# Merging the routing stage and the experts' stage of a mixture-of-experts kernel into one

**Profiler page.** One profiled execution on the slowest core, in us unless ns is written; L12 is line 12 of the kernel. 1 busy time (PEld: TensorE's weight loads), 2 busy tenths in 40 slices (PEclk: granted clock), 3 DMA queues, 4 the chain that ended last, 5 costly groups with the idle time before them and its releaser, 6 DMA issues.

```text
span 682.7 us, 10666 instructions
## 1 busy us (share of the span) xinstructions
PE 593.4 (87%) x3636; PEld 465.2 (68%) x3636; DVE 415.3 (61%) x783; ACT 301.9 (44%) x494; POOL 166.8 (24%) x242
## 2 busy tenths in 40 slices
PE   3779999856776658858999999999999999999995
PEld 1568777642343337636888888888888888888884
DVE  3737887756999966864445545544555454545543
ACT  3556666444999835632322232232232333322232
POOL 3627575727677726100000000000000000000000
PEclk9979999797899956968999999999999999999999
DMA  9400000010000007743221223121133112241221
GB/s 245 177 2 1 2 2 1 2 35 30 1 0 1 1 0 259 217 95 103 68 70 63 61 63 124 61 69 71 63 92 92 61 62 67 66 127 63 61 61 46
DMA packets 37354, 45.92 MB, mean 67 GB/s; under 512 B 10640, under 2 KB 24608, under 8 KB 37184
## 3 DMA queue, kind: packets, MB, share of 16 engines
q1 hardware_dynamic: 34224, 41.19, 20.2%
q0 software_dynamic: 1008, 3.67, 1.6%
q10 hardware_dynamic: 2080, 0.52, 0.4%
HBM read 41.04 MB, written 4.33 MB: 66 GB/s over the span
## 4 chain that ended last, share of the span: by engine, by line
PE 53%; DVE 1%; ACT 0%; issue 0%; DVEq 0%
PE psG L1434 6%; PE psU L1434 6%; PE psU L1436 6%; PE psU L1435 6%; PE psY L1447 6%; PE psG L1436 6%; PE psG L1435 6%; PE psY L1450 6%; PE psY L1449 6%; PE psT L1460 1%; DVE x_tok L1538 0%; ACT x_tok L1502 0%; DVE act_lo L1531 0%; DVE x_tok L1529 0%; DVE x_tok L1525 0%; ACT act_hi L1496 0%
## 5 line engine op out<-in xcount | busy, mean ns | idle before, releaser
L1496 ACT ACTIVATE act_hi<-x_tok 128x512 fp32r<-128x512 f32 x88 | 55.6, 631 | 197.5 <-DVE x_tok L1529 197.5
L1525 DVE TENSOR_TENSOR x_tok<-psU,x_tok 128x512 f32<-128x512 f32 x88 | 60.9, 692 | 109.0 <-PE psU L1436 109.0
L1531 DVE TENSOR_TENSOR act_lo<-x_tok,act_hi 128x512 fp32r<-128x512 f32 x88 | 61.0, 693 | 63.8 <-ACT act_hi L1496 63.8
L1490 ACT ACTIVATE x_tok<-psG 128x512 f32<-128x512 f32 x88 | 52.6, 598 | 48.0 <-PE psG L1436 48.0
L1434 PE MATMUL psG<-h3T_hi,wg_lo 128*128 (+1 forms) x176 | 69.4, 394 | 2.2 <-PEq L1135 2.2
L1447 PE MATMUL psY<-act_hi,wd_lo 128*128 128x512 f32 x176 | 68.9, 392 | 1.6 <-DVE act_lo L1531 1.6
L1412 POOL DMA_DIRECT2D out_dram<-x_tok x3 | 2.3, 775 | 276.1 <-DVE x_tok L1538 276.1
L1434 PE MATMUL psU<-h3T_hi,wu_lo 128*128 (+1 forms) x176 | 69.0, 392 | 0.0
L1436 PE MATMUL psU<-h3T_hi,wu_hi 128*128 (+1 forms) x176 | 69.0, 392 | 0.0
L1435 PE MATMUL psU<-h3T_lo,wu_hi 128*128 (+1 forms) x176 | 68.9, 392 | 0.0
L1435 PE MATMUL psG<-h3T_lo,wg_hi 128*128 (+1 forms) x176 | 68.7, 390 | 0.0
(11 more groups left out here) (222 smaller groups left out, 1180.4 us busy)
## 6 DMA issues: line engine op xcount, KB each, us to landing
cw_rows<-cw_spill SPq DMA_DIRECT2D x80, 128.0 KB, 2.9
cw_rows<-cw_spill SPq DMA_DIRECT2D x16, 224.0 KB, 2.8
cw_rows<-cw_spill SPq DMA_DIRECT2D x16, 192.0 KB, 2.8
w_stage<-in_L_ffn_w_gate_dram SPq DMA_DIRECT2D x11, 256.0 KB, 4.1
w_stage<-in_L_ffn_w_up_dram SPq DMA_DIRECT2D x11, 256.0 KB, 3.4
cw_rows<-cw_spill SPq DMA_DIRECT2D x16, 160.0 KB, 2.6
wg_nat<-in_L_attn_w_gate_dram SPq DMA_DIRECT2D x1, 2048.0 KB, 9.0
x_spill<-x_tok SPq DMA_DIRECT2D x1, 2048.0 KB, 7.6
```

The source lines that it names most:

```text
L1490: nc.scalar.activation(a[s % 2][:, :], psG[s % 2][:, :], ACT.Silu).then_inc(s_silu, 1)
L1496: nc.scalar.activation(a_hi[s % 2][:, :], a[s % 2][:, :], ACT.Copy).then_inc(s_hi, 1)
L1525: nc.vector.tensor_tensor(a[s % 2][:, :], psU[s % 2][:, :], a[s % 2][:, :], ALU.mult).then_inc(s_t, 1)
L1531: nc.vector.tensor_tensor(a_lo[s % 2][:, :], a[s % 2][:, :], a_hi[s % 2][:, :].bitcast(F32), ALU.subtract).then_inc(s_lo, 1)
```

**Starting point.**

| what | us |
|---|---|
| median of three runs | 680.45 |
| lowest and highest | 678.64, 683.94 |
| the profiled execution | 684.22 |
| its span, first to last instruction | 682.7 |
| routing stage | 256.3 to about 309 |
| first token group, from its first matmul to that of the next group | 309.95 to 400.28 |

**Computes.**

```python
logits = h @ gate_w.T
scores = softmax(logits)
topk_w, topk_idx = top_k(scores, 6)
cw = zeros((T, 16)); cw[t, topk_idx] += topk_w
for e in range(16):
    g = h @ w_gate[e].T
    u = h @ w_up[e].T
    out = silu(g) * u @ w_down[e].T
    y = y + cw[:, e:e+1] * out
x = x + y
```

**Modification.**

`route_stage` and `experts_stage` become one function, `moe_stage`, with one block.

- **Order of units.** `W_UNITS` now goes by pair of slices: gate, up and down of pair 0, then of pair 1, and so on. `psW` has two banks in place of three.
- **Routing.** The nine passes keep their steps, but only six units (0 to 5, slices 0 to 3) stand in them, one each in passes 0, 1, 2, 4, 5 and 7. Rows of pairs 0 and 1 go into the `cw_rows` buffers, those of pairs 2 to 7 are written over x, after the spill of x to DRAM. `front(0, 0)` stands in pass 3.
- **The choice in two parts.** Tiles 0 to 3 (group 0) are done within passes 2 to 5, their shares turned, copied and stored in pass 6. Tiles 4 to 15: the maxima and the Exp come after the last pass, the softmax in slice 3 of group 0, `max` in slice 5, `match_replace` in slice 7. Their shares are turned and copied in slices 9, 11 and 13 and stored by SP in slices 11, 13 and 15.
- **Group 0.** The other 27 units: two in each even slice from 2 on, one in each odd slice, for the pair of slices after. PE's order is back(s-2), front(s), units. The table of Silu is loaded once the second Exp is done.
- **SP** issues the rows of shares, the unit loads and the stores in one order.
- Groups 1 to 3 keep their order.

```diff
-W_UNITS = [(m, j) for m in range(3) for j in range(NCH // 2)]
+W_UNITS = [(m, j) for j in range(NCH // 2) for m in range(3)]
...
+CW_AFTER = {4: 0, 17: 1, 20: 2, 23: 3}
+
+
+def moe_stage(nc, k):
...
+        psG = [b.ps(f"psG{n}", [P, GT]) for n in range(2)]
+        psU = [b.ps(f"psU{n}", [P, GT]) for n in range(2)]
+        psY = b.ps("psY", [P, DC, GT])
+        psT = b.ps("psT", [P, 2, D])
+        psAux = b.ps("psAux", [P, 2, D])
+        psW = [psAux, psT]
...
+        START_UNIT = {0: 0, 1: 1, 2: 2, 4: 3, 5: 4, 7: 5}
...
+        def turn_units(s):
+
+            if s < 2:
+                return []
+            j = s // 2 + 1
+            if j == NCH // 2:
+                return []
+            return [3 * j, 3 * j + 1] if s % 2 == 0 else [3 * j + 2]
...
+                sp.dma_start(k.x2_dram, k.x[:, :, :]).then_inc(k.x2_spilled, 16)
+                for u in range(5):
+                    next_unit(u + W_RING)
+                store_shares(0)
+                sp.wait_ge(k.cw_stored[0], 16)
+                for s in range(NCH):
+                    expert_weights(0, s)
+                    if s == 1:
+                        next_unit(5 + W_RING)
+                    if s > 2:
+                        for u in turn_units(s - 1):
+                            next_unit(u + W_RING)
+                    if s in (11, 13, 15):
+                        store_shares(s // 2 - 4)
...
                 def unit(u):
                     m, j = W_UNITS[u]
                     pe.wait_ge(k.w_loaded[u % W_RING], landed[u])
-                    if u >= 3:
-                        pe.wait_ge(s_wlo, u - 2)
+                    if u >= 2:
+                        pe.wait_ge(s_wlo, u - 1)
+                    if u - 1 in CW_AFTER:
+                        pe.wait_ge(s_cwTsb[CW_AFTER[u - 1]], 1)
...
+                for i in range(NP + 1):
+                    if i in START_UNIT:
+                        unit(START_UNIT[i])
+                    if i < NP:
+                        rows(i)
+                    if i > 0:
+                        logits(i - 1)
+                    if i == 3:
+                        pe.wait_ge(s_wlo, 2)
+                        front(0, 0)
+                    if i == 6:
+                        shares(4)
+                    if i > 0:
+                        logits_out(i - 1)
+                pe.wait_ge(s_lgsb, NP)
+                front(0, 1)
+                for s in range(2, NCH):
+                    back(s - 2, s - 2, 0)
+                    if s % 2 == 0:
+                        pe.wait_ge(s_wlo, 3 * (s // 2) + 2)
+                    front(0, s)
+                    for u in turn_units(s):
+                        unit(u)
+                        if u in CW_AFTER:
+                            shares(u)
+                    pe.wait_ge(s_wlo, 3 * ((s - 1) // 2) + 3)
+                back(LAST - 1, LAST - 1, 0)
...
+                exponentials(1, tiles, NT)
+                nc.scalar.preload_act_table(ACT.Silu)
+                act.wait_ge(k.x2_spilled, 16)
+                silu(0, 0)
+                silu(1, 1)
+                high(0, 0)
+                high(1, 1)
+                for s in range(2, NCH):
+                    silu(s, s)
+                    for u in turn_units(s)[0:1]:
+                        high_weights(u)
+                    high(s, s)
+                    for u in turn_units(s)[1:]:
+                        high_weights(u)
...
+                dve.wait_ge(s_lgsb, NP)
+                maxima(late)
+                for s in range(2):
+                    product(s, s)
+                for s in range(2):
+                    shared(0, s)
+                for s in range(2):
+                    low(s, s)
+                for s in range(2, NCH):
+                    product(s, s)
+                    shared(0, s)
+                    low(s, s)
+                    for u in turn_units(s):
+                        low_weights(u)
+                    if s == 3:
+                        softmax(late, 1)
+                    if s == 5:
+                        largest(late)
+                    if s == 7:
+                        chosen(late)
```

More of the change, by code:

```diff
@@ L1105, in route_stage @@
         top = b.sb("top", [P, NT, 8])
[L1106 to L1115, removed]
@@ L1122, in route_stage @@
-        s_cwTsb = [b.sem(f"r_cwTsb{half}") for half in range(2)]
+        (s_lgT, s_lgTsb, s_lg, s_lgsb, s_ex, s_step, s_share, s_cwT, s_wT, s_whi, s_wlo) = (
+            b.sem("r_" + n) for n in (
+                "lgTd", "lgTsb", "lg", "lgsb", "exd", "step", "shared", "cwTd", "wT", "whi", "wlo"))
+        s_cwTsb = [b.sem(f"r_cwTsb{n}") for n in range(NG)]
+        s_cw = [b.sem(f"e_cw{n}") for n in range(2)]
+        (s_gate, s_up, s_silu, s_t, s_a, s_ahi, s_alo, s_down, s_ysb, s_T, s_out, s_res) = (
+            b.sem("e_" + n) for n in ("gate", "up", "silu", "t", "a", "ahi", "alo", "down", "ysb", "T", "out",
+                                      "res"))
@@ new lines, in shares, with rows @@
+                def shares(u):
+                    g = CW_AFTER[u]
+                    pe.wait_ge(s_wlo, u)
+                    pe.wait_ge(s_share, 1 if g == 0 else 2)
+                    ps = psW[(u + 1) % 2][0:E, :, :].rearrange("p t d -> p (t d)")
+                    for n in range(tiles):
+                        last = nc.tensor.transpose(ps[:, n * P:(n + 1) * P], share[:, g * tiles + n, :], k.ident[:, :])
+                    last.then_inc(s_cwT, 1)
+                def rows(i):
+                    pe.wait_ge(s_h0, i + 1)
+                    pe.wait_ge(s_h1, i + 1)
+                    if i >= 2:
+                        pe.wait_ge(s_lo, i - 1)
+                    for t in range(2):
+                        for c in range(DC):
+                            last = nc.tensor.transpose(psH[i % 2][:, c, t * P:(t + 1) * P],
+                                                       h_rows(i, t)[:, c * P:(c + 1) * P], k.ident[:, :])
+                    last.then_inc(s_hT, 1)
@@ new lines, in logits @@
+                def logits(i):
+                    pe.wait_ge(s_gwlo, 1)
+                    pe.wait_ge(s_lo, i + 1)
+                    if i:
+                        pe.wait_ge(s_lgTsb, i)
+                    cols = slice(i * 2 * P, (i + 1) * 2 * P)
+                    for c in range(DC):
+                        nc.tensor.matmul(psLT, gwT_lo[:, c, :], k.h_hi[:, c, cols], start=(c == 0), stop=False)
+                        nc.tensor.matmul(psLT, gwT_hi[:, c, :], k.h_lo[:, c, cols], start=False, stop=False)
+                        last = nc.tensor.matmul(psLT, gwT_hi[:, c, :], k.h_hi[:, c, cols], start=False,
+                                                stop=(c == DC - 1))
+                    last.then_inc(s_lgT, 1)
@@ L1507, in turn @@
                         silu(n, s)
-                        if before and s == 0:
+                        if s == 0:
                             sums_out(g - 1)
                         high(n, s)
-                turn(0, False)
-                with act.Fori(1, NG) as g:
-                    turn(g, True)
                 sums_out(NG - 1)
@@ new lines, in chosen, with product @@
+                def chosen(r):
+                    settled()
+                    for n in range(r.start, r.stop):
+                        last = nc.vector.match_replace(rest[:, n, :], top[:, n, :], score[:, n, :], 0.0)
+                    in_turn(last)
+                    settled()
+                    nc.vector.tensor_tensor(share[:, r, :], score[:, r, 0:E], rest[:, r, 0:E], ALU.subtract
+                                            ).then_inc(s_share, 1)
+                def product(n, s):
@@ L1538, in output @@
                     nc.vector.tensor_tensor(rows, psT[:, :, :], rows, ALU.add).then_inc(s_out, 1)
-                def turn(g, before):
-                    for s in range(NCH):
-                        middle(g, s)
-                        if before and s in (1, 2):
+                early, late = slice(0, tiles), slice(tiles, NT)
+                nc.vector.memset(score[:, :, E:], -1.0)
+                dve.wait_ge(s_gwhi, 1)
+                nc.vector.tensor_tensor(gwT_lo[:, :, :], psGw, gwT_hi[:, :, :].bitcast(F32),
+                                        ALU.subtract).then_inc(s_gwlo, 1)
@@ new lines, in _ @@
+                row(0)
+                for i in range(NP + 1):
+                    if i + 1 < NP:
+                        row(i + 1)
+                    if i in START_UNIT:
+                        low_weights(START_UNIT[i])
+                    if i < NP:
+                        cols = slice(i * 2 * P, (i + 1) * 2 * P)
+                        dve.wait_ge(s_hi, i + 1)
+                        nc.vector.tensor_tensor(k.h_lo[:, :, cols], psH[i % 2],
+                                                k.h_hi[:, :, cols].bitcast(F32), ALU.subtract).then_inc(s_lo, 1)
+                    if i == 3:
+                        softmax(early, 0)
```

(20 more changed lines are left out.)

398 lines of the change are left out of this document (159 added, 239 removed).

**Forecast.** PE alone sets the token groups' length; the stretch from routing's start to the first back can shrink. 23.4 - 11.9 - 1.3 - 1.8 - 0.3 = 8.1, from 684.2 to 676.1, or 672.4 from the median 680.45; range 669 to 676.

**Effect.** The kernel now needs 1.1% less time.

The changed kernel takes 674.9 us (median of four runs, 669.9 to 676.4) against 681.5 for the kernel before in the same comparison. The ratio is 0.9891, with a 95 % interval of 0.9853 to 0.9929: faster by 1.1 %. The execution profiled took 676.42 us, 7.8 less than the 684.22 of the one before.

The account below looks back on a forecast made before the run.

Parts of the forecast that it names:

- The way to the first back: Routing up to group 0's first back: without the wait for all weights and whole choice, 293.7 instead of 317.1, 23.4 us less.
- 6.8 us: From last logits in SBUF to first back: maxima, Exp, Silu's table, silu(0), DVE operations and hand-overs, ending at 293.7.
- the one that put front(0,1), 2.7 us, under ACT's chain: Between last logits and first back: front(0,1) lies under the chain, and PE idles for the remaining 4 us.
- the term of 1.8: Group 0's start: PE's 4 idle us lower the clock, costing 1.8 us; could be nothing or twice that.
- 11.9 for 27 units: Group 0: 27 units now stand among its matmuls, each 0.44 us on PE, adding 11.9 us.
- The term of 0.3 for the later part of the choice: Group 0, turns 3, 5 and 7: DVE's choice of 12 tiles; only the last passes the slack, 0.3 us, at most 1.5.
- the 1.3 for the shares: Group 0: three sets of shares, four transposes each and a small gap, add 1.3 us on PE.
- the slow rival: Group 0: exchange of two PSUM buffers instead of three paces units, 0.7 us each, 19 us: 691.5; chance 0.12.
- The forecast took 1.28: Ahead of first back: Silu's table load, 1.28 us, unhidden; by the skill's drain rule 1.4 later, gain 6.7, 673.8.
- the cold case: Routing: the clock stays at 0.50, first back at 303, 9.3 us later, 681.7; chance 0.20.
- Stalls at the units: Group 0: PE waits 0.3 us at each of 27 units, 8 us, gain gone, 680.5; chance 0.14.
- The rival in which the clock holds through the wait: Clock does not fall in the wait and routing needs 2.4 us less: 668.2; chance 0.06.

Follow-up runs that it names:

- warm: Changed kernel plus identity transposes that compute nothing in PE's waits in the last passes and ahead of the first back: 672.8 us, ratio 0.9867 to before.
- double_units: Changed kernel with each of group 0's 27 units turned twice into the same bank: 687.6 us, ratio 1.0087 to the kernel before.
- silu_first: Changed kernel with later maxima and Exp moved into slices 2 and 3, softmax to slice 4, PE's order kept: 676.2 us, ratio 0.9910 to before.
- one_part: Changed kernel with the split of the choice undone, all 16 tiles chosen after the last logits: 684.9 us, ratio 1.005 to the kernel before.
- front_nine_silu: Changed kernel with front(s) before back(s-2), nine units in the routing passes, later Exp and table moved into slice 3: 670.9 us, ratio 0.9840 to before.
- front_nine: Changed kernel with front(s) before back(s-2) in group 0 and nine units in the routing passes: 670.2 us, ratio 0.9844 to before.

**Why the prediction was right, and which terms were off.**

**The way to the first back.** The last copy of logits was put 23.65 us after rows(1) (286.9 less 263.25), and ended at 23.8. Each of the nine passes was put from rows of before, and the sum came out by errors that cancelled, which is luck. Pass 2 took 3.0 us, not 2.2, because the clock was still 0.50 for its first 2.7 us, and pass 3 took 4.7, not 4.5; pass 6 took 3.4, not 3.9, and passes 7 and 8 together 4.05, not 4.4. From there the prediction had 6.8 us and the trace 7.5. The step that was off is the one that put front(0,1), 2.7 us, under ACT's chain: at the low clock it took 4.4, and the second product waited 0.94 us for it. First back: 30.45 forecast, 31.3 measured; in the three traces in which the clock stayed up for front(0,1) after the same work, 29.7 to 30.1.

**The clock.** The prediction had it at 1.00 until 289 and then one dip. It fell at 284.8 already, before the long wait, after passes in which PE was busy for 2.60 of 4.00 and 3.46 of 4.80 us without idling more than 0.94 at a time. It had read from the earlier trace rows that 2.26 of 4 had kept the clock up, which was true of that stretch and no rule. In the traces of this kernel there were two dips, and the term of 1.8 measured 2.9 in one trace and 1.3 in the other behind the first back (99.66 and 98.11 against `warm`'s 96.78), and 1.2 ahead of it (31.3 against double_units' 30.1).

The prediction also took the 4.4 idle us of before as what had lowered the clock there. Its traces show otherwise: it fell some 5 us ahead of that wait, while PE waited now and then for the last unit loads. It was 0.79 from 292 to 296 and 0.50 from 296 to 299.7, with PE busy 2.29 of 4.00 and 3.28 of 3.70 us. The second trace of the kernel before has the same:

```profile
290.00:294.00 4.00, 2.48 (x12) 1.79 (x12) 2.46 (x6) 1.97 (x4) 0.00 (x0) 0.77 0.90 199
294.00:298.00 4.00, 3.59 (x15) 2.21 (x13) 3.50 (x19) 1.80 (x3) 0.00 (x0) 0.50 0.54 130
298.00:302.00 4.00, 0.19 (x1) 0.00 (x0) 3.97 (x41) 0.60 (x1) 0.00 (x0) 0.50 0.01 2
```

So the dip behind the wait came as forecast, from a row that did not show its cause; that it hangs on the wait is shown by the variants.

**Units and shares.** 11.9 for 27 units was right to 0.1 by double_units. The term of 0.3 for the later part of the choice was nothing: PE has no wait from 299.3 to 391.9. What remains of `warm`'s 96.78 over 83.1 + 11.9 + 1.3 is 0.5; no run says where, and none measures the 1.3 for the shares by itself. Two slips change no chance: 27 x 0.7 is 18.9, so the slow rival stands at 691.3, and the idle us in a slice are 1.23 and 2.27 by the earlier trace rows.

**The table.** The forecast took 1.28 and set beside it the 2.66 of the Trainium skill (ScalarE: Activation LUTs, What ACT_TABLE_LOAD costs). Here the load stands 0.02 us behind an Exp and silu 0.02 us behind the load, and the two switches of silu_first look the same. No trace here shows the drain, and the measurement decides.

**The sum.** 8.1 was forecast, 6.1 and 7.6 are the stage's gains in the two traces against 137.0, and the timed ratio gives 1.1 %, 7.4 us. What the sum set too low is the loss by the clock. Against the 1.8 of the sum it was 4.1 in one trace and 2.5 in the other. The forecast for the profiled execution, 676.1, met 676.42; 2.3 us of the drop came from stages that the change doesn't touch, so that this is so near is luck. The forecast of 672.4 lies 2.5 below the median measured, 1.0 of it because the median of before was 681.5 in the comparison and 680.45 in the forecast; the median itself depends on where the clock is low in stages that nobody touched (the start of routing lay between 252 and 257 us in the traces).

**The rivals.** The clock was up from 268 on, so the cold case didn't come, though the clock was the term with the greatest error. Stalls at the units and pacing by the two buffers did not show. The rival in which the clock holds through the wait did not come in this kernel; with work in the wait it did. What the prediction didn't say, and one_part shows, is how the gain divides: everything but the split of the choice costs what it brings, and the split is the gain.

**What to carry to other kernels.**

Work moved from a stage of its own into one whose bound is the same engine is paid in full there; it pays only by what leaves the path with it, here the choice and its way through DRAM. Build the time of a new order from the rows of one pass, and then look for the second chain that ends near the first, and for each wait of PE: what stands in the queue behind it may run at half clock. Where a gap remains, put the next independent work of the same engine ahead of the waiting one: one line moved gave 4.0 us more in the medians, where the whole change had given 7.1.

**What the runs showed of the hardware.**

- TensorE's clock went from 1.00 to 0.51, from 2.4 to 1.2 GHz, at 284.8 us in the changed kernel. In the 8.8 us before, PE was busy 2.60 of 4.00 and 3.46 of 4.80 us and never idle over 0.94. After the same work it fell in three traces and stayed up in three.
- With PE idle for 2.8 to 3.4 us between front(0,1) and the first back, the clock was low at the first back in four traces of four; with that wait filled it was 1.00 in five of five.
- After the same steps of PE the clock rose some 12 us after rows(1) in one execution (front_nine_silu) and 7 in another (front_nine).
- A switch of ACT's table took 1.28 us, with 0.02 us on either side, also right behind an ACTIVATE.
- 18 matmuls of 512 columns took 4.1 us at clock 1.00 and 7.1 at 0.56.
